# More buffers for gathered rows, results and expert weights, and the weight split in three parts, in a routed feed-forward stage

**Profile.** One profiled execution on the slowest core, in us unless ns is written; L12 is line 12 of the kernel. 1 busy time (PEld: TensorE's weight loads), 2 busy tenths in 40 slices (PEclk: granted clock), 3 DMA queues, 4 the chain that ended last, 5 costly groups with the idle time before them and its releaser, 6 DMA issues.

```text
span 491.2 us, 7521 instructions
## 1 busy us (share of the span) xinstructions
PE 366.2 (75%) x1592; PEld 253.2 (52%) x1593; DVE 284.4 (58%) x667; ACT 235.0 (48%) x457; POOL 208.8 (42%) x173
## 2 busy tenths in 40 slices
PE   3950009579959989919798989999998878879910
PEld 3310005354425566616476868777776656657600
DVE  0999986899975509999152233534846636363400
ACT  2778928246355555702433323555744553635310
POOL 2040000271420565735862375566856346354331
PEclk9995557799999999978999999999999889989975
DMA  7920000220000750500377789577759588865451
GB/s 230 382 86 0 1 0 0 73 101 1 1 1 1 255 194 1 182 1 0 88 248 271 173 168 220 116 194 162 198 167 276 177 213 225 274 133 88 60 64 21
DMA packets 33224, 61.97 MB, mean 126 GB/s; under 512 B 5104, under 2 KB 6384, under 8 KB 33200
## 3 DMA queue, kind: packets, MB, share of 16 engines
q1 hardware_dynamic: 24464, 40.94, 25.3%
q0 software_dynamic: 8736, 20.77, 21.2%
HBM read 42.70 MB, written 19.01 MB: 126 GB/s over the span
## 4 chain that ended last, share of the span: by engine, by line
DMA 31%; PE 30%; DVE 17%; issue 10%; ACT 5%; POOL 4%; SPq 1%; POOLq 1%; DVEq 0%; ACTq 0%
DMA out<-y,row_i 20%; DMA out<-y,last_rows 5%; PE ps_gu L868 4%; PE ps_s L816 3%; PE ps_s L800 3%; DMA out<-x_sb 3%; DVE ctx_sb L1069 2%; PE ps_y L886 2%; PE ps_gu L852 2%; PE ps_s L814 2%; PE ps_gu L854 2%; PE ps_gu L853 2%; PE ps_m L829 1%; POOL out L467 1%; PE ps_y L852 1%
## 5 line engine op out<-in xcount | busy, mean ns | idle before, releaser
L467 POOL DMA_INDIRECT out<-y,row_i x31 | 52.1, 1680 | 68.1 <-DMA out<-y,row_i 36.6
L1331 DVE TENSOR_TENSOR xl<-ps_s,xh 128x512 fp32r<-128x512 f32 x39 | 26.9, 690 | 84.6 <-ACT xh L678 84.6
L852 PE MATMUL ps_gu<-w_high,xh 128*128 x156 | 66.7, 427 | 2.4 <-issue 0.9
L453 POOL DMA_INDIRECT xg<-z_dram,tok_i x39 | 57.8, 1483 | 21.6 <-issue 8.8
L853 PE MATMUL ps_gu<-w_low,xh 128*128 x156 | 62.6, 401 | 0.0
L854 PE MATMUL ps_gu<-w_high,xl 128*128 x156 | 62.6, 401 | 0.0
L1249 DVE TENSOR_TENSOR w_low<-w_raw,w_high (+1 forms) x16 | 54.3, 3396 | 11.7 <-issue 9.6
L733 ACT ACTIVATE y<-ps_y 128x512 f32<-128x512 f32 x39 | 23.2, 594 | 73.2 <-DMA out<-y,row_i 49.5
L655 ACT ACTIVATE w_high<-w_raw (+1 forms) x16 | 44.4, 2774 | 11.5 <-DMA w_raw<-in_L_ffn_experts_down 7.6
L432 POOL TENSOR_TENSOR hb<-sg,upc 128x256 f32<-128x256 f32 x16 | 16.3, 1018 | 65.3 <-ACT upc L637 65.3
L427 POOL TENSOR_SCALAR z_sb<-x_sb,rstd,nb 128x512 f32<-128x512 f32 x16 | 14.1, 895 | 64.6 <-DVE nb L1197 58.7
(11 more groups left out here) (233 smaller groups left out, 766.9 us busy)
## 6 DMA issues: line engine op xcount, KB each, us to landing
w_raw<-in_L_ffn_experts_gate_up SPq DMA_DIRECT2D x16, 1024.0 KB, 6.1
w_raw<-in_L_ffn_experts_down SPq DMA_DIRECT2D x16, 512.0 KB, 6.2
x_sb<-in_x SPq DMA_DIRECT2D x4, 1024.0 KB, 9.2
z_dram<-z_sb SPq DMA_DIRECT2D x16, 256.0 KB, 2.5
out<-x_sb SPq DMA_DIRECT2D x2, 2048.0 KB, 11.0
xg<-z_dram,tok_i POOLq DMA_INDIRECT x39, 5.2
w_sh<-in_L_ffn_shared_gate_w SPq DMA_DIRECT2D x1, 512.0 KB, 12.9
w_sh<-in_L_ffn_shared_up_w SPq DMA_DIRECT2D x1, 512.0 KB, 11.6
```

Source lines behind the costliest of these rows:

```text
L453: g.indirect_dma_start(out=xg[:, t % GATHERS, :], out_offset=None, in_=z_dram, in_offset=bass.IndirectOffsetOnAxis(ap=tok_i[:, t:t + 1], a ...
L467: g.indirect_dma_start(out=out, out_offset=bass.IndirectOffsetOnAxis(ap=slots, axis=0), in_=y2[:, p, :], in_offset=None, compute_op=ALU.ad ...
L852: mm(bank, high[:, ks], w_of(w[0], k), start=(k == 0), stop=False)
L1331: v.tensor_tensor(xl[:, s, :], ps_s[s][:], xh[:, s, :].bitcast(f32), ALU.subtract).then_inc(e_xl, 1)
```

**Starting point.**

- time, median of 3: 490.51 us (489.86 to 493.79)
- profiled execution: 492.95 us, span 491.2 us, mean granted clock 0.905
- busy: PE 75%, VectorE 58%, ScalarE 48%, GpSimd 42%
- chain that ended last, by engine: DMA 31%, PE 30%, VectorE 17%, issue 10%
- of it, scatters (`out<-y`): 20% and 5%
- one scatter / one gather on GpSimd, mean: 1680 ns x39 (31 + 8) / 1483 ns x39
- ScalarE's copy of y waited for a scatter: 49.5 us + 10.4 us
- VectorE's split of a weight, mean: 3396 ns x16
- ScalarE's split of a weight, mean: 2774 ns x16

**Computes.**

```python
# x: (4, 512, 512), ctx_512: (4, 512, 128), all float32; E = 16 experts, K = 2, F = 256
x = x + attention(ctx_512, layernorm(x), Wq, Wk, gamma_raw)   # a top-k mask over 512 x 512 scores

def ffn(h):                                  # h = layernorm(x): 2048 rows of 512
    scores = sigmoid(h @ gate_w)
    _, selected = top_k(scores + expert_bias, K)
    top = take_along_axis(scores, selected)
    top = top / (top.sum(-1) + 1e-20)
    shared = silu(h @ shared_gate_w) * (h @ shared_up_w) @ shared_down_w
    comb = zeros((2048, E)).at[rows, selected].add(top)
    for e in range(E):
        g, u = split(h @ experts_gate_up[e], 2)
        routed += comb[:, e:e+1] * (silu(g) * u @ experts_down[e])
    return shared + routed
x = x + ffn(layernorm(x))
```

**Patch.**

`GATHERS` goes from 4 to 8, and a gather runs seven tiles ahead and is issued before the scatter of its step. Four y buffers take the place of two. Six experts can be loaded (five high parts as before), and the split of a weight goes in three parts, of which one or two are done before and the rest after the gating step. The place for this comes from `x_sb`, whose rows now lie under the weights and buffers, so the output of the attention part is stored in three pieces at other points. The order of the last two tiles on TensorE changes too.

```diff
+LOADED = 6
+YBUFS = 4
 AHEAD = 3
-GATHERS = 4
+LAG = 4
+GATHERS = 8
+LEAD = 7
+PARTS = 3
...
-            sp.wait_ge(y_mm, T)
+            sp.wait_ge(inv_mm, 1)
             sp.wait_ge(ex_ld, 96)
             load_expert(3)
-            sp.wait_ge(inv_mm, 1)
+            store_out(HALF, T - TB, o_st)
+            store_out(T - TB, T, o_st)
+            sp.wait_ge(y_mm, T)
             sp.wait_ge(ex_ld, 128)
             load_expert(4)
-            store_out(1)
+            sp.wait_ge(o_st, 32)
+            for e in range(RING, LOADED):
+                sp.wait_ge(ex_ld, 32 * e)
+                load_expert(e)
...
+            def scatter(c, slots, k=None):
+                t = c if k is None else GROUP * k + c
                 g.wait_ge(e_yev, t + 2)
...
+                for back in range(1, YBUFS):
+                    if k is not None:
+                        g.wait_ge(y_st[(c - back) % YBUFS], more + 16 * (k + (c - back) // YBUFS))
+                    elif c - back >= YBUFS:
+                        g.wait_ge(y_st[(c - back) % YBUFS], more + 16 * ((c - back) // YBUFS))
+                    elif c >= back:
+                        g.wait_ge(y_st[(c - back) % YBUFS], 16)
...
             def step(t):
-                if t == 4:
-                    g.wait_ge(o_st, 48)
-                if t >= 4:
-                    scatter(t - 4, t % 2, row_i[:, t - 4:t - 3])
-                g.wait_ge(e_tr, t + 1)
-                g.wait_ge(e_h, t + 1)
-                gather(t + GATHERS)
+                if t >= 1:
+                    g.wait_ge(e_h, t)
+                gather(t + LEAD)
+                if t == LAG:
+                    g.wait_ge(o_st, 32)
+                if t >= LAG:
+                    scatter(t - LAG, row_i[:, t - LAG:t - LAG + 1])
...
             def step(c, u=None):
                 t, s = c if u is None else GROUP * u + c, c % 2
                 copy_x(t + 1, 1 - s)
                 if u is not None or c >= 2:
                     copy_h(t - 2, s)
+                if u is not None or c >= 1:
+                    e = next_expert(t - 1)
+                    split_next(e, (0, 1))
                 sigm(t, s)
-                split_next(t)
+                if u is not None or c >= 1:
+                    split_next(e, (2,))
                 if u is not None or c >= 3:
-                    put_y(c - 3, u)
+                    copy_y(c - 3, u)
...
+            def split_low(e, parts=range(PARTS)):
                 high, low = split(e)
-                v.tensor_tensor(low, raw(e), high.bitcast(f32), ALU.subtract).then_inc(wl_rd, 1)
+                for c in parts:
+                    d.wait_ge(wh_rd, PARTS * e + (c + 1))
...
+                    v.tensor_tensor(low[:, cs], raw(e)[:, cs], high[:, cs].bitcast(f32), ALU.subtract).then_inc(wl_rd, 1)
```

More of the change, by code:

```diff
@@ L36 @@
 ATTENTION_AT, PREFIX_AT, INVERT_AT = HALF - 2, HALF + 1, HALF + 5
-FIRST, GROUP, LAST = 5, 4, 2
+FIRST, GROUP, LAST = 9, 4, 2
 GROUPS = (SLOT_TILES - FIRST - LAST) // GROUP
@@ L81, in link, with x_row @@
         self.done()
+def x_row(i):
+    return (i + HALF) % T
 def row(t, i):
@@ L110, in build @@
         ones_e = sb("ones_e", [P, E])
-        x_sb = sb("x_sb", [P, T, H])
+        hT = sb("hT", [P, 2, F])
         m_sb = sb("m_sb", [P, P])
@@ L189, in build @@
         row_i = sb("row_i", [P, SLOT_TILES], i32)
[L190 to L193, removed]
+        last_rows = sb("last_rows", [P, LAG + LEAD], i32)
+        more_f = sb("more_f", [1, SLOT_TILES])
+        more_i = sb("more_i", [1, SLOT_TILES], i32)
         def place(*sets):
@@ L202, in place @@
             return *made, [sb(n, sh, dt) for n, sh, dt in sets[-1]]
[L210 to L213, removed]
-            [("xnT_low", [P, HALF, H], f32r), ("up_to_high_2", [P, (RING - 1) * WCOLS - HALF * H], f32),
[L215 to L218, removed]
+        (xnT, z_sb, _, sig, _, sim, _, w_sh, x_sb, ctx_sb, ctxT, gT), (
+                xnT_low, _, w_sh_high, z_high, _, slot_a0, slot_a1, _, w_sh_low), (_, w_raw, _, y2_late), (
+                w_high, w_low, _, xg, xh, xl, hh, hl, y2) = place(
+            [("xnT", [P, HALF, H], f32), ("z_sb", [P, 4, H], f32), ("high_0", [P, WCOLS], f32), ("sig", [P, HALF, N], f32),
+             ("raw_0", [P, RING * WCOLS - 3 * WCOLS - HALF * N + WCOLS], f32), ("sim", [P, T, N], f32),
+             ("to_w_sh", [P, 3 * WCOLS - T * N], f32), ("w_sh", [P, 1, WCOLS], f32), ("x_sb", [P, T, H], f32),
+             ("ctx_sb", [P, T, C], f32), ("ctxT", [P, B, N], f32), ("gT", [P, B, N], f32)],
+            [("xnT_low", [P, HALF, H], f32r), ("up_to_high_2", [P, (RING - 1) * WCOLS - HALF * H], f32),
+             ("w_sh_high", [P, KC * 2 * F], f32r), ("z_high", [P, 2, H], f32r), ("raw_0_to_2", [P, 3, WCOLS], f32),
+             ("slot_a0", [P, T, 3, SLOT_TILES], bf16), ("slot_a1", [P, T, 3, SLOT_TILES], bf16),
+             ("up_to_w_sh", [P, WCOLS - T * 3 * SLOT_TILES], f32), ("w_sh_low", [P, KC * 2 * F], f32r)],
+            [("high_of_raw", [P, RING, WCOLS], f32), ("w_raw", [P, LOADED, WCOLS], f32), ("rows_6_and_7", [P, HALF * H - WCOLS], f32),
+             ("y2_late", [P, 2, H], f32)],
+            [("w_high", [P, RING, WCOLS], f32r), ("w_low", [P, LOADED, WCOLS], f32r),
+             ("to_xg", [P, T * H - WCOLS - GATHERS // 2 * ZCOLS], f32), ("xg", [P, GATHERS, ZCOLS], f32), ("xh", [P, 2, H], f32r),
+             ("xl", [P, 2, H], f32r), ("hh", [P, 2, F], f32r), ("hl", [P, 2, F], f32r), ("y2", [P, 2, H], f32)])
@@ L282, in build @@
         lr_rd = sem("lr_rd")
-        g_ld = [sem(f"g_ld{i}") for i in range(GATHERS)]
+        g_ld = [sem(f"g_ld{i}") for i in range(4)]
         e_tr, e_xh, e_xl, e_gu, e_sg, e_h, e_htr, e_hh, e_hl, e_y, e_yev = (sem("e_" + n) for n in (
             "tr", "xh", "xl", "gu", "sg", "h", "htr", "hh", "hl", "y", "yev"))
-        o_st = sem("o_st")
-        y_st = [sem(f"y_st{i}") for i in range(2)]
+        x_st, o_st = sem("x_st"), sem("o_st")
+        y_st = [sem(f"y_st{i}") for i in range(YBUFS)]
         def w_gu(w, k):
@@ L296, in raw, with gathered_rows, y_buf @@
         def raw(e):
-            return row(w_raw, (e + 4) % RING)
+            return row(w_raw, e % LOADED)
         def split(e):
-            return row(w_high, (e + 2) % RING), row(w_low, (e + 4) % RING)
+            return row(w_high, (e + 2) % RING), row(w_low, e % LOADED)
+        def gathered_rows(t):
+            return row(xg, (t + GATHERS // 2) % GATHERS)
+        def y_buf(s4):
+            return y2[:, s4, :] if s4 < 2 else y2_late[:, s4 - 2, :]
         def filled_groups(eng):
@@ L348, in _, with store_out @@
             out_rows = out[0:B * N, :].rearrange("(t p) n -> p t n", p=P)
[L350 to L353, removed]
+            def store_out(first, last, landed):
+                sp.wait_ge(xs_rd, last)
+                sp.dma_start(out_rows[:, first:last, :], x_sb[:, x_row(first):x_row(first) + last - first, :]).then_inc(landed, 16)
             load_expert(0)
@@ L426, in layernorm @@
                         g.wait_ge(zt_tr, i - 3)
-                    g.tensor_scalar(z_sb[:, j % 4, :], x_sb[:, i, :], rstd[:, 2, other:other + 1], nb2[:, i:i + 1], ALU.mult, ALU.add).then_inc(z_rd, 1)
+                    g.tensor_scalar(z_sb[:, j % 4, :], x_sb[:, x_row(i), :], rstd[:, 2, other:other + 1], nb2[:, i:i + 1], ALU.mult, ALU.add).then_inc(z_rd, 1)
             def gate(i, s):
@@ L452, in gather @@
             def gather(t):
-                g.indirect_dma_start(out=xg[:, t % GATHERS, :], out_offset=None, in_=z_dram,
-                                     in_offset=bass.IndirectOffsetOnAxis(ap=tok_i[:, t:t + 1], axis=0)).then_inc(g_ld[t % GATHERS], 16)
-            def scatter(t, p, slots):
-                g.wait_ge(e_yev, t + 2)
[L460 to L465, removed]
+                if t >= 4:
+                    g.wait_ge(g_ld[t % 4], 16 * (t // 4))
+                g.indirect_dma_start(out=gathered_rows(t), out_offset=None, in_=z_dram,
+                                     in_offset=bass.IndirectOffsetOnAxis(ap=tok_i[:, t:t + 1], axis=0)).then_inc(g_ld[t % 4], 16)
+            def scatter(c, slots, k=None):
+                t = c if k is None else GROUP * k + c
+                g.wait_ge(e_yev, t + 2)
+                if c > YBUFS or k is not None:
+                    more = g.value_load(more_i[0:1, bass.ds(t, 1)], min_val=0, max_val=16)
+                for back in range(1, YBUFS):
[5 more added lines that the diff above has]
+                        g.wait_ge(y_st[(c - back) % YBUFS], 16)
                 g.nop(nofuse=True)
                 g.indirect_dma_start(out=out, out_offset=bass.IndirectOffsetOnAxis(ap=slots, axis=0),
-                                     in_=y2[:, p, :], in_offset=None, compute_op=ALU.add).then_inc(y_st[p], 16)
+                                     in_=y_buf(c % YBUFS), in_offset=None, compute_op=ALU.add).then_inc(y_st[c % YBUFS], 16)
             first_layernorm(0)
@@ L500, in _ @@
             g.wait_ge(tab_rd, 4)
```

(141 more changed lines are left out.)

49 lines of the change are left out of this document (22 added, 27 removed).

**Effect.** Run time went down by 4.2%.

The kernel after takes 470.96 us (median of 4, 468.47 to 471.43), the kernel before 490.54 us: ratio 0.9575, 95% interval 0.9538 to 0.9612, so 4.3% faster.

The account below looks back on a forecast made before the run. Two near-equal limits, scatters (183 us) and TensorE (181 us), were to make the expert stage 195 to 197 us, 17 to 19 us less, with the end unchanged. 490.5 - 18 gave 473 us, range 462 to 484.

Parts of the forecast that it names:

- TensorE's pace: Expert stage, 39 tiles: where TensorE sets the pace, second products end 4.76 us apart, 181 us for 38 steps.
- The gain read from the chain of waits: After 337 us, scatters wait on one another; most of the 33 us above TensorE's pace arises there; four y buffers end the buffer wait.
- the earlier weights, the thirds and the gathers seven ahead: Expert stage: these only let TensorE keep its pace, with the same DMA bytes; no gain of their own was given.
- The order between experts as a second limit: An expert's first scatter still waits for all of the last expert: 15 changes at 6.5 plus 0.75 us, 109 us.
- the scatters' own pace: Expert stage: 109 us for 15 expert changes plus 74 us for 23 other scatters at 3.2 us, 183 us together.
- The end after the last copy of y: From the last copy of y to the kernel's end: stays at 17 us as before.
- The strongest way to the other side: Scatters beside weight loads land in 8.5 us, expert changes cost 30 us more, GpSimd falls behind; the kernel takes 494 us.

**Why the prediction was right in its time and direction, and wrong in its cause.**

The kernel went from 490.5 to 471.0 us, ratio 0.9575; 473 us was forecast, with 462 to 484 as the range and 0.86 for faster by over 1%. That it came so near is partly luck: about half of the cause was put at nothing, and two terms were off in opposite ways.

**The main cause.** The expert stage lost time because ScalarE and VectorE, through which every tile passes in order, were stopped for longer than TensorE, working on other tiles, could bridge. ScalarE was stopped by copies of y that waited for a scatter (59.9 us in all before), both by the split of an expert's weight in one instruction (2.8 us on ScalarE, 3.4 us on VectorE), and ScalarE also by a weight not yet landed (up to 4.1 us at once, 8.1 us in all). TensorE then waited for the small copies behind them, and its granted clock was lower too (0.91 between 380 and 440 us before, 1.00 after). The change shortens both kinds of stop: four y buffers, and a weight split in thirds between the small steps, one tile later than before on ScalarE. The runs that show it: from the new kernel, two y buffers put back cost 11.1 us (482.0 us, ratio 0.980); the weight in one piece on each engine, placed so that no new wait came of it, cost 10.7 us (481.7 us, ratio 0.983). From the other side, with gathers four ahead and five loaded experts, four y buffers with the old split gave 491.5 us, hardly any gain (ratio 0.996, 0.992 to 1.000); the thirds with two y buffers 482.6 us (0.986); both together 475.5 us (0.971). The last 4.5 us are the sixth loaded expert and the gathers seven ahead: with only the gathers put back to four ahead the new kernel took 475.0 us (0.963), and as the intervals overlap on both sides, how the 4.5 us divide is open. The buffers' new places, the earlier stores and the new order of the last two tiles were in every run but the kernel before, so their share is not shown.

**TensorE's pace, 4.76 us a tile: right.** The time between the ends of two tiles' second products was taken from the old trace. The new kernel has the same 4.76 us where TensorE paces, and keeps 4.85 us a tile over the whole stage.

**The gain read from the chain of waits: wrong.** The forecast took the chain of scatter behind scatter after 337 us as the cause, and the wait for a y buffer, on which TensorE then waits, as the thing to take away; of the earlier weights, the thirds and the gathers seven ahead it said that they "only let TensorE keep its pace". With four y buffers and the old split no copy of y waited for a scatter any more, and the time stayed at 491.5 us: ScalarE stopped 7.3 and 8.1 us for weights and their splits instead, and TensorE lost 2.9 and 3.6 us each time, about what a scatter cost it with two y buffers put back (a stop of 7.2 us, 2.8 us lost). Undoing the thirds cost 10.7 us, undoing the y buffers 11.1 us: the thirds were about half of the cause, not a help beside it. The chain names only the wait that ended last. Nor were its scatters all 7.6 to 8.6 us long, as the forecast read it after 337 us: those it shows took 4.6 to 8.6 us.

**The order between experts as a second limit: the mechanism held, its term did not.** The first scatter of an expert still waits for all of the last expert, as forecast. The forecast had 183 us for the scatters' own pace, 181 us for TensorE's, and 195 to 197 us for the stage in all, since two near limits would cost more than either. Measured, the scatters went from first to last start in 193.4 us (263.6 to 457.0; 211.5 us before), 10 us more than their term, but the copies of y in 184.2 us, only 3 us above TensorE's term. With four buffers the tiles run ahead and the scatters trail behind; of ScalarE's 17.8 us of waiting for them 12.4 us are for the last eleven. So the stage gave 29.5 us, not 17 to 19.

The Trainium skill, "DMA: Bandwidth & Descriptors", section on rules for kernel authors, says that an accumulating DMA reads its destination and writes it later, that another DMA's write which lands in between is lost, and that the earlier DMA's semaphore has to be waited for. No run here took this order away.

**The end after the last copy of y, put at 17 us as before: wrong by 5.2 us.** Since the scatters trail, the last one started 10.7 us after the last copy of y, against 5.4 us before, and the end came 22.2 us after that copy. This error and the one on the stage have opposite signs, and that is luck: -29.5 + 1.6 + 5.2 = -22.7 us between the profiled spans, -19.6 us between the medians, with -18 us forecast.

**The strongest way to the other side, scatters that land in 8.5 us: did not come.** They land in 5.1 us at the median (4.4 to 8.9), before 5.3 (4.5 to 8.6). The forecast's sum took 6.5 us at each change of expert; those in the chain that ended last took 4.4 to 8.5 us after the change. The DMA share between 380 and 440 us went from 0.76 to 0.72.

**What thirds cost.** VectorE's third takes 1.225 us, so three take 3.68 us where one piece took 3.36 us; ScalarE's take 3.15 us in place of 2.77 us. The Trainium skill, "VectorE: DVE Perf Modes", section on the TRN2 errata, gives (N + 151) / 0.96 GHz for an fp32 `tensor_tensor` add of N elements a partition. For this subtraction that makes an estimate of 1.224 us for 1024 elements and 3.357 us for 3072. The traces' medians, 1.225 and 3.359 us, agree. The cut costs about 0.3 us a weight on VectorE and 0.4 us on ScalarE, and pays, since where no wait intervenes TensorE sets the pace and not either of them.

**What to carry to other kernels.**

Where several in-order engines hand a tile on, list everything that can stop each of them for longer than a tile's slack: a wait for a buffer, a load, and one long instruction. Taking away the one that the chain of waits names may only promote the next; four y buffers with the old split gave 0.4%, with the thirds 2.9%. Cut background work to pieces that fit between the small steps, and when one part of a change is undone for a test, look first whether the edit brought a wait of its own: here the place of the split in one piece moved the time from 481.7 to 493.0 us (ratios 0.983 and 1.001) with the same instructions.

**What the runs showed of the hardware that was not expected.**

A stop of ScalarE passes to TensorE only in part. With two y buffers put back, a wait of 7.2 us for a scatter cost it a gap of 2.8 us; with four y buffers and the old split, waits of 4.5 and 5.3 us for a weight, each with the 2.8 us split behind it, cost gaps of 2.9 and 3.6 us. In the kernel before, 4.1 us and the split cost 1.9 us.

Before the change, the granted clock was 0.79 between 385 and 390 us, around and after a gap of 1.87 us that ended at 386.4 us, and 0.66 between 400 and 405 us around two gaps of about 1 us. Not every gap did this: after one of 1.56 us that ended at 414.3 us it was 1.00 up to 430 us. After the change no gap over 0.9 us lies between 262 and 440 us, and the clock is 1.00 over all of that stretch.
